# Attention over 32 images: a new prologue, group statistics by 32x32 transposes, and the low half of P of four tiles on GpSimd

**Profile.** How to read it: one execution, slowest core, us unless ns; L and a number is a source line. 1 busy time by engine, 2 the same in 40 slices (tenths; PEclk the granted TensorE clock), 3 DMA queues, 4 the chain that set the end, 5 groups by cost and what they waited for, 6 DMA issues and landing times.

```text
span 1726.7 us, 23432 instructions
## 1 busy us (share of the span) xinstructions
PE 1690.1 (98%) x8620; PEld 851.6 (49%) x8620; DVE 1273.0 (74%) x2722; ACT 855.1 (50%) x1221; POOL 257.6 (15%) x164
## 2 busy tenths in 40 slices
PE   4799999999999999999999999999999999999998
PEld 3355554555545555555455555555545545545544
DVE  5777777777777777777777777777777777777764
ACT  1555455554455554555554555554554554555542
POOL 0111011111111110111110111110111110111100
PEclk7999999999999999999999999999999999999999
DMA  2455655556655565554656554656555565455455
GB/s 79 98 109 124 135 105 128 110 127 130 131 103 111 126 128 128 130 110 104 131 130 125 112 131 99 135 127 130 108 129 106 128 129 135 104 118 120 99 110 110
DMA packets 560129, 204.21 MB, mean 118 GB/s; under 512 B 542352, under 2 KB 543632, under 8 KB 560016
## 3 DMA queue, kind: packets, MB, share of 16 engines
q1 hardware_dynamic: 560016, 202.71, 55.2%
HBM read 34.87 MB, written 33.55 MB: 40 GB/s over the span
## 4 chain that ended last, share of the span: by engine, by line
PE 95%; DVE 2%; DMA 1%; ACT 1%; issue 1%; SPq 0%; DVEq 0%; POOL 0%; POOLq 0%
PE ps_s L595 37%; PE ps_x L595 19%; PE ps_o L651 13%; PE ps_o L652 13%; PE ps_o L653 13%; DVE negmax L409 1%; DMA pb<-in_proj_b 0%; ACT prob L309 0%; PE ps_x L601 0%; DMA pt_lo<-p_lo 0%; DVE t_lo L391 0%; PE ps_o L674 0%; PE ps_x L607 0%; DVEq L365 0%; ACT t_hi L299 0%
## 5 line engine op out<-in xcount | busy, mean ns | idle before, releaser
L317 ACT ACTIVATE p_hi<-prob,inverse 128x1024 f16<-128x1024 f32 x256 | 293.9, 1148 | 375.5 <-DVE inverse L433 375.5
L309 ACT ACTIVATE prob<-ps_s,shift,unscale 128x1024 f32<-128x1024 f32 x256 | 308.4, 1205 | 292.5 <-DVE shift L422 292.5
L409 DVE TENSOR_REDUCE negmax<-ps_s 128x1 f32<-128x1024 f32 x256 | 312.8, 1222 | 129.2 <-PE ps_s L595 129.2
L595 PE MATMUL ps_s<-n_hi,t_hi 128*128 128x512 f16 x1024 | 389.3, 380 | 0.0
L595 PE MATMUL ps_s<-n_lo,t_hi 128*128 128x512 f16 x1024 | 389.1, 380 | 0.0
L595 PE MATMUL ps_s<-n_hi,t_lo 128*128 128x512 f16 x1024 | 389.1, 380 | 0.0
L651 PE MATMUL ps_o<-pt_hi,v_hi 128*128 128x512 f16 x1024 | 387.9, 379 | 1.2 <-DMA pt_lo<-p_lo 1.2
L653 PE MATMUL ps_o<-pt_hi,v_lo 128*128 128x512 f16 x1024 | 388.0, 379 | 0.0
L652 PE MATMUL ps_o<-pt_lo,v_hi 128*128 128x512 f16 x1024 | 388.0, 379 | 0.0
L438 DVE SCALAR_TENSOR_TENSOR p_lo<-prob,inverse,p_hi 128x1024 f16<-128x1024 f32 x256 | 327.8, 1280 | 1.2 <-ACT p_hi L317 1.2
L404 DVE TENSOR_SCALAR dquery<-ps_x,vecs,unscale 128x1 f32<-128x1 f32 x256 | 67.6, 264 | 162.8 <-ACT v_hi L304 162.8
(11 more groups left out here) (79 smaller groups left out, 1713.8 us busy)
## 6 DMA issues: line engine op xcount, KB each, us to landing
ximg<-in_x SPq DMA_DIRECT2D x32, 1024.0 KB, 5.7
out<-ximg SPq DMA_DIRECT2D x31, 1024.0 KB, 4.7
pt_hi<-p_hi SPq DMA_TRANSPOSE x256, 3.1
pt_lo<-p_lo SPq DMA_TRANSPOSE x256, 3.1
out<-ximg SPq DMA_DIRECT2D x2, 512.0 KB, 2.6
wqkv<-in_qkv_w SPq DMA_DIRECT2D x1, 768.0 KB, 4.7
wpt<-in_proj_w_t SPq DMA_DIRECT2D x1, 256.0 KB, 5.7
nb_<-in_norm_b SPq DMA_DIRECT2D x1, 128.0 KB, 5.6
```

The source lines that it names most:

```text
L309: nc.scalar.activation(prob[:, j, :], ps_s[g % 2][:, :], ACT.Exp, bias=shift[:, j:j + 1], scale=unscale[:, 0:1], accum_out=rowsum[:, j:j + ...
L317: nc.scalar.activation(p_hi[:, j, :], prob[:, j, :], ACT.Copy, scale=inverse[:, j:j + 1]).then_inc(phi_ready, 1)
L409: V.tensor_reduce(negmax[:, g % GT:g % GT + 1], ps_s[g % 2][:, :], AX.X, ALU.max, negate=True).then_inc(max_ready, 1)
L595: last = T.matmul(dst, lhs(k), rhs(k), start=(n == 1), stop=(n == 3 * chunks))
```

**Timings so far.**

| | before |
| --- | --- |
| time, median of 3 runs | 1725.89 us (1724.94 to 1727.73) |
| profiled execution: its time, its span | 1728.52 us, 1726.7 us |
| busy: TensorE, VectorE, ScalarE, GpSimd | 98%, 74%, 50%, 15% |
| TensorE busy in 0 to 15, 15 to 30, 30 to 45 us | 8.50, 3.76, 11.02 us |
| granted TensorE clock in the same stretches | 1.00, 0.50, 0.61 |
| TensorE busy in 45 to 60, 60 to 75, 75 to 90 us; in 90 to 1690 us | 14.09, 9.69, 11.44 us; all of it |
| TensorE's waits, 45 to 95 us | VectorE v_lo 3.1, chan 2.7, t_lo 1.7, var 0.8, GpSimd n_lo 1.4 us |
| TensorE's waits after 95 us | one, of 1.2 us, for the last transposes |
| f32 products in the prologue: M, W2, biases | 3.8, 3.2, 5.1 us |
| weights landed; first use of them with the norm's bias | 5.5 us; 6.97 us |
| one statistics instruction pair of VectorE (half an image's channels) | 1.28 us |
| tiny VectorE operation; GpSimd power | 0.16 us; 0.71 us |
| GpSimd tensor_scalar over 128x1024 f32, two of them | 2.22 us |

**Task.**

```python
# x: (32, 256, 32, 32) f32; 8 groups; EPS = 1e-5
xr = x.reshape(B, GROUPS, C // GROUPS, H, W)
mean = xr.mean(axis=(2, 3, 4), keepdims=True)
var = xr.var(axis=(2, 3, 4), keepdims=True)
h = ((xr - mean) * jax.lax.rsqrt(var + EPS)).reshape(B, C, H, W)
h = h * w[None, :, None, None] + b[None, :, None, None]
qkv = jnp.einsum('bchw,oc->bohw', h, qkv_w) + qkv_b[None, :, None, None]
q, k, v = jnp.split(qkv, 3, axis=1)          # q, v: (B, N, C), k: (B, C, N), N = 1024
attn = jax.nn.softmax(jnp.einsum('bqc,bck->bqk', q, k) * C ** (-0.5), axis=-1)
h = jnp.einsum('bqk,bkc->bqc', attn, v)      # back to (B, C, H, W)
return x + jnp.einsum('bchw,oc->bohw', h, proj_w) + proj_b[None, :, None, None]
```

**Modification.** Weights come in three transfers, on two queues, image 0 in two. M and W2 are made from weights scaled first, the biases lie beside M in PSUM, and the largest value over the partitions is found by a matmul (the values spread on a diagonal, times a matrix of ones) and a reduction. Of image 0 only 128 queries of T are made ahead of tile 0, the other 384 after its scores. Group statistics are made on VectorE alone: 32x32 transposes bring the 32 channels of a group into one row and back; the two small products of every image go. The statistics of image b + 1 are now made in slots 0, 1 and 2 of image b, its normalisation in slot 3. For tiles 0 to 3 the low half of P is made by GpSimd in two operations instead of one on VectorE.

```diff
-    T_AT = {0: (0, 0, 1), 2: (0, 1, 1), 4: (1, 0, 0), 6: (1, 1, 0)}
-    DEV_AT, MEANS_AT = 1, 7
-    STATS_AT = {5: 0, 6: 1}
-    NORMALISE_AT = 2
-    HIGH_AT = {2: 0, 3: 1}
+    T_AT = {1: (0, 0, 1), 2: (0, 1, 1), 5: (1, 0, 0), 6: (1, 1, 0)}
+    STATS_AT = {0: 0, 1: 1}
+    GROUP_AT = 2
+    NORMALISE_AT = 3
+    HIGH_AT = {3: 0, 4: 1}
     LOAD_AT = 1
+    POOL_LOW = (0, 1, 2, 3)
...
+            qkv_v = qkv_w.rearrange("(s p t) c -> p s (t c)", s=3, t=CK)
+            sp.dma_start(wqk[:, :, :].rearrange("p (s t) c -> p s (t c)", s=2), qkv_v[:, 0:2, :]).then_inc(wqk_loaded, 16)
+            for c in range(CK):
+                sp.dma_start(ximg[:, 0, c, :], x_v[0][:, c, :]).then_inc(x0_loaded[c], 16)
+            sp.dma_start(wv[:, :, :].rearrange("p t c -> p (t c)"), qkv_v[:, 2, :]).then_inc(wv_loaded, 16)
+            sp.dma_start(wpt[:, :, :].rearrange("p t c -> p (t c)"),
+                         proj_w_t.rearrange("(p t) c -> p (t c)", t=CK)).then_inc(projw_loaded, 16)
...
+            def probability_low(g):
+                j = g % GT
+                pool.wait_ge(phi_ready, g + 1)
+                G.tensor_scalar(prob[:, j, :], prob[:, j, :], inverse[:, j:j + 1], None, ALU.mult).then_inc(prob_scaled, 1)
+                pool.wait_ge(prob_scaled, POOL_LOW.index(g) + 1)
+                G.tensor_tensor(p_lo[:, j, :], prob[:, j, :], p_hi[:, j, :], ALU.subtract).then_inc(plo_pool, 1)
...
+            G.memset(mhalf[:, :], -0.5).then_inc(consts, 1)
+            pool.wait_ge(ones_ready, 1)
+            G.affine_select(ident[:, :], ones[:, :], [[-1, P]], ALU.is_equal, 0.0, base=0,
+                            channel_multiplier=1).then_inc(ident_ready, 1)
+            pool.wait_ge(wqk_loaded, 16)
+            pool.wait_ge(norm_loaded, 16)
+            nw_all = nwb[:, 0, :].unsqueeze(1).broadcast_to([P, CK, C])
+            G.tensor_tensor(wqs[:, :, :], wqk[:, 0:CK, :], nw_all, ALU.mult).then_inc(wqs_ready, 1)
+            pool.wait_ge(consts, 1)
             inverse_deviation(0)
...
-            nc.gpsimd.partition_all_reduce(top[:, :], amax[:, 0:2], P, bass.bass_isa.ReduceOp.max).then_inc(top_ready, 1)
+            at = slice(HALF, N)
+            pool.wait_ge(rstd_ready, 1)
+            for c in range(CK):
+                G.tensor_scalar(norm32[:, c, at], ximg[:, 0, c, at], wide_t[:, 0, 2 * c:2 * c + 1], rstd[:, c:c + 1],
+                                ALU.subtract, ALU.mult).then_inc(norm0[c][1], 1)
+            pool.wait_ge(wv_loaded, 16)
+            G.tensor_tensor(wvs[:, :, :], wv[:, :, :], nw_all, ALU.mult).then_inc(wvs_ready, 1)
+            c = CK - 1
+            pool.wait_ge(nhi0[c][1], 1)
+            G.tensor_tensor(n_lo[:, 0, c, at], norm32[:, c, at], n_hi[:, 0, c, at], ALU.subtract).then_inc(nlo0[c][1], 1)
+            probability_low(0)
+            inverse_deviation(1)
+            probability_low(1)
+            probability_low(2)
+            split_low(1, 0)
+            probability_low(3)
+            split_low(1, 1)
             add_bias(0)
...
+            add_bias(1)
+            for b in range(2, B):
...
+            nc.scalar.dma_start(cols[:, :], small).then_inc(small_loaded, 16)
+            nc.scalar.dma_start(nwb[:, :, :].rearrange("p s c -> p (s c)"),
+                                norm_wb.rearrange("(a c) -> a c", a=1).broadcast_to([P, 2 * C])).then_inc(norm_loaded, 16)
+            act.wait_ge(ones_ready, 1)
+            nc.scalar.activation(table[:, :], ones[:, 0:1], ACT.Exp)
+            for c in range(CK):
+                split_high0(c, 0)
+            act.wait_ge(factor_ready, 1)
             for k in range(CK):
...
+                nc.scalar.activation(m_hi[:, k, :], m_place(k), ACT.Copy, scale=factor[:, 0:1]).then_inc(mhi_ready, 1)
+            for c in reversed(range(CK)):
+                split_high0(c, 1)
+            act.wait_ge(piece_done, pieces["first",] + 1)
+            act.wait_ge(tbias_ready, 1)
             for m in range(CK):
...
+                last = nc.scalar.activation(t_hi[:, 0, m, 0:P], bank_of("first")[:, m * P:(m + 1) * P], ACT.Identity,
+                                            bias=tbias[:, m:m + 1])
+            last.then_inc(piece_hi, 1)
+            act.wait_ge(factor_ready, 2)
+            nc.scalar.activation(w2_hi[:, :, 0:C], w2_place, ACT.Copy, scale=factor[:, 1:2]).then_inc(w2hi_ready, 1)
             for g in range(SLOTS + 1):
                 b, i = divmod(g, QT)
                 if g < SLOTS:
                     v_high(b, i)
+                if g == 0:
+                    for m in range(CK):
+                        t_high(0, m, 0)
...
+                V.bn_aggr(chan[:, 2 * c:2 * c + 2], stats[:, c, :, :].rearrange("p h s -> p (h s)")).then_inc(gstep, 1)
+            def group_stats(b):
+                n = 6 * b + CK
+                dve.wait_ge(gstep, n)
+                V.transpose(chan_t[:, :], chan[:, :]).then_inc(gstep, 1)
+                dve.wait_ge(gstep, n + 1)
+                V.bn_stats(gstats[:, :], chan_t[:, :]).then_inc(gstep, 1)
+                dve.wait_ge(gstep, n + 2)
+                V.bn_aggr(grp[:, :], gstats[:, :]).then_inc(gstep, 1)
+                dve.wait_ge(gstep, n + 3)
+                V.tensor_copy(wide[:, :, :], grp[:, :].unsqueeze(2).broadcast_to([P, 2, 32])).then_inc(gstep, 1)
+                dve.wait_ge(gstep, n + 4)
+                V.transpose(wide_t[:, :, :].rearrange("p s f -> p (s f)"),
+                            wide[:, :, :].rearrange("p s f -> p (s f)")).then_inc(wide_ready, 1)
+                dve.wait_ge(wide_ready, b + 1)
+                V.scalar_tensor_tensor(out=var[:, :], in0=wide_t[:, 0, 1:2 * CK:2], scalar=EPS, in1=wide_t[:, 1, 0:2 * CK:2],
                                        op0=ALU.add, op1=ALU.add).then_inc(var_ready, 1)
...
+            def fold_bias(t, w):
+                V.scalar_tensor_tensor(out=prob[:, GT - 1, t % 4 * C:(t % 4 + 1) * C], in0=w, scalar=1.0, in1=nwb[:, 1, :], op0=ALU.mult, op1=ALU.mult,
+                                       accum_out=wsum[:, t:t + 1]).then_inc(dstep, 1)
+                steps[0] += 1
+            V.memset(ones[:, :], 1.0).then_inc(ones_ready, 1)
+            step(V.memset(chan[:, :], 0.0))
...
+            dve.wait_ge(wqk_loaded, 16)
+            dve.wait_ge(norm_loaded, 16)
+            V.tensor_tensor(wks[:, :, 0:C], wqk[:, CK:2 * CK, :], nwb[:, 0, :].unsqueeze(1).broadcast_to([P, CK, C]), ALU.mult)
+            for t in range(CK, 2 * CK):
+                fold_bias(t, wqk[:, t, :])
             settle()
...
+            V.scalar_tensor_tensor(out=wks[:, :, C:C + 1], in0=wsum[:, CK:2 * CK].unsqueeze(2), scalar=VEC,
+                                   in1=bsmall[:, CK:2 * CK].unsqueeze(2), op0=ALU.mult, op1=ALU.add).then_inc(wks_ready, 1)
+            for t in range(CK):
+                fold_bias(t, wqk[:, t, :])
             settle()
...
+            V.scalar_tensor_tensor(out=bq[:, :], in0=wsum[:, 0:CK], scalar=VEC, in1=bsmall[:, 0:CK], op0=ALU.mult,
+                                   op1=ALU.add).then_inc(bq_ready, 1)
+            dve.wait_ge(bq_ready, 1)
+            dve.wait_ge(wks_ready, 1)
+            V.tensor_tensor(bqk[:, :].unsqueeze(2), bq[:, :].unsqueeze(2), wks[:, :, C:C + 1], ALU.mult).then_inc(bqk_ready, 1)
             for c in range(CK):
                 channel_stats(0, c)
...
+            group_stats(0)
+            def largest(n, rows, done):
+                dve.wait_ge(done, 1)
+                step(V.tensor_reduce(amax[:, n:n + 1], rows, AX.X, ALU.max, apply_absolute_value=True))
+                settle()
...
+                V.tensor_scalar(spread[:, n, :], ident[:, :], amax[:, n:n + 1], None, ALU.mult).then_inc(spread_ready, 1)
+            def scale_from(n):
+                dve.wait_ge(top_done, n + 1)
+                step(V.tensor_reduce(top[:, n:n + 1], ps_o[n][:, 0:P], AX.X, ALU.max))
+                settle()
+                step(V.tensor_scalar(quarter[:, n:n + 1], top[:, n:n + 1], 1e-30, 1.0 / TOP, ALU.max, ALU.mult))
+                settle()
+                V.reciprocal(factor[:, n:n + 1], quarter[:, n:n + 1]).then_inc(factor_ready, 1)
+            def normal_low0(c, h):
+                dve.wait_ge(nhi0[c][h], 1)
+                at = slice(h * HALF, (h + 1) * HALF)
+                V.tensor_tensor(n_lo[:, 0, c, at], norm32[:, c, at], n_hi[:, 0, c, at], ALU.subtract).then_inc(nlo0[c][h], 1)
+            largest(0, ps_s[0][:, M_AT:T_COL + CK], m_done)
+            step(V.tensor_copy(raw[:, 0:CK + 1], ps_s[0][:, T_COL:T_COL + CK + 1]))
...
+            dve.wait_ge(rstd_ready, 1)
+            for c in range(CK):
+                V.tensor_scalar(norm32[:, c, 0:HALF], ximg[:, 0, c, 0:HALF], wide_t[:, 0, 2 * c:2 * c + 1], rstd[:, c:c + 1],
+                                ALU.subtract, ALU.mult).then_inc(norm0[c][0], 1)
+            scale_from(0)
+            dve.wait_ge(factor_ready, 1)
+            settle()
```

(202 more changed lines are left out.)

267 lines of the change are left out of this document (83 added, 184 removed).

**Outcome.** Change in run time: -0.87%.

The kernel after takes 1711.7 us (median of 4 runs, 1710.88 to 1712.49) beside 1726.81 us of the kernel before on the same chip: a ratio of 0.9913, 95% interval 0.9896 to 0.9931. It is 15.1 us faster, and lies above the predicted range of 1694 to 1709 us. The profiled executions, of 1726.7 and 1708.9 us span, differ by 17.8 us: the profiled execution of the kernel before took 1728.52 us, 1.7 us over its median, and that of the kernel after 1710.88 us, 0.8 us under its own.

What follows compares the result with a forecast made beforehand. The prediction took TensorE, busy 98% of the span, as the bound in most of the run. Gains of 15.5 + 1.5 + 8.3 = 25.3 us were to turn 1725.9 us into about 1701 us, range 1694 to 1709.

Steps and rivals of the forecast that it cites:

- the start: Up to the end of tile 0's scores: they end near 30 us instead of 45.79 us, 15.5 us earlier.
- the first tiles: From the end of tile 0's scores to the values product, 39.1 us before: 1.5 us taken off.
- The first queries and their low parts: In the start, after W2 at 22 or 24 us: ready by 25 us, ahead of tile 0's scores.
- the low clock: In the start, scores of tile 0: counted at 5.2 us.
- VectorE's low half of P ran beside the exponential: In the first tiles: this 1.28 us operation runs beside ScalarE's exponential, so moving it to GpSimd buys little.
- can hold TensorE: In the first tiles: GpSimd's n_lo, 2.13 us, queued behind two slow operations per tile, may delay TensorE; no cost given.
- The 2.7 us wait for the statistics of image 2: In the first tiles: statistics of image 2 leave this stretch, so TensorE no longer waits 2.7 us for them.
- The steady part: After 90 us: 59 group products leave TensorE, each moving the next matmul by 0.14 us, 8.3 us gained.
- the strongest way to a slower kernel: VectorE's dependent steps and later normalisation make TensorE wait about 1 us in each of 31 images: 1732 us; held unlikely.

**Why the prediction was wrong.**

The forecast was 1701 us, from 15.5 us gained at the start, 1.5 us in the first tiles and 8.3 us after them. Measured were 1711.7 us, 15.1 us less than the kernel before. In the profiles the three terms are 15.75 us gained, 6.03 us lost and 8.08 us gained, 17.8 us in all; the other 2.7 us lie between the profiled executions and the medians. Of the 25.3 us forecast, 7.5 are missing in the profiles, and all of them in the first tiles.

**The start: right in size, in part by luck.** The end of the scores of tile 0 was forecast near 30 us by adding the new steps one after the other, and came at 30.02 us, against 45.77 us before. Two steps were off and cancelled. The first queries and their low parts were to be ready at 25 us and were ready at 27.2 us, as GpSimd's half of the normalisation (4.22 us) and its scaling of the v weights held W2 until 21.8 us. The scores were taken at the low clock, 5.2 us, and took 2.76 us at the high one.

Read from the two chains of waits, 4.2 us are gained up to the end of the power that makes the inverse deviation of image 0 on GpSimd. Behind it 6.1 us are the GpSimd reduction with the silent gap of 5.74 us ahead of it, 4.6 us the T and V product that shrank to 128 queries of T, 3.6 us the statistics of image 1 with their group product, which no longer stand ahead of the scores, and 2.4 us the clock in the scores. Lost are 5.4 us: VectorE's steps from the scale to the low half of M (3.6 us) gave way to GpSimd's normalisation, the v weights and W2 (9.0 us). These pieces were not taken apart by runs. One was tested in the new order: with GpSimd's reduction over the partitions put back for the largest value of M alone, the kernel took 1724.5 us, 12.8 us more, for a 0.38 us operation with 5.5 us of silence ahead of it and 6.9 us behind it. The 12.8 us are what the reduction costs in the new order and no share of the gain: in the kernel before only the gap ahead was on the chain.

**The first tiles: wrong, and this is the step that failed.** The prediction took 1.5 us off, since VectorE's low half of P ran beside the exponential and moving it would bring little; that GpSimd's queue "can hold TensorE" was named, but given no price, so the four tiles' low halves on GpSimd stood in the sum at nothing. The stretch became 6.03 us longer. TensorE waited 7.25 us for n_lo of image 1, the low half of the normalised image that GpSimd makes behind the low halves of P of tiles 1 and 2, and then ran at half the clock for 5.4 us, which cost 2.8 us more. With the low half of P made by VectorE again for all tiles, and nothing else changed, the kernel took 1707.1 us, 4.6 us less (good to about 1 us), and this stretch 40.95 us instead of 45.41. So the part of the change that was to unload VectorE costs about 4.6 us; without it the time was still 6 us above the forecast.

Two things were not worked out. GpSimd's two operations take 5.0 to 6.0 us a tile, and before the stall 5.1 to 7.3 us pass from one tile's maximum to the next: GpSimd was busy for 24.8 of the 30 us from 45 to 75 us, just when image 1 needed it. And the work on GpSimd holds up VectorE: with the power for image 1 put behind the low half of tile 1 in GpSimd's queue TensorE waited only 0.6 us for n_lo, but VectorE's operations grew (the shift of the logits 0.93 us for 0.16, the two normalisations 2.35 for 1.53, one low half of P 3.17 for 1.28) and the time stayed at 1712.3 us. How much of the 4.6 us is the length of GpSimd's operations, and how much is this, no run separates.

**The rest of this stretch: off by 3 us, the cause not shown.** Even with the low halves back on VectorE the first tiles take 1.6 us more than before, not 1.5 us less. What follows is read from the traces and was not tested. The remaining 384 queries of T (1.96 us of TensorE), their halves, a bias sum and the statistics of image 1 now lie between tiles 0 and 1. The maximum of tile 1 begins 6.9 us after the scores of tile 0, against 5.1 us before. The 2.7 us wait for the statistics of image 2 did go, as forecast.

**The steady part: right.** 59 small matmuls for the group means, of 0.14 us each, were to give 8.3 us; the stretch is 8.08 us shorter. Putting 64 products of that size back added 8.6 us to the time, 0.14 us each. TensorE has no wait there in either kernel but the last one of 1.2 us, so the strongest way to a slower kernel that the prediction named, 1 us lost in each image to the new statistics on VectorE, did not come about.

**The main cause of the outcome.** The kernel is faster because the scores of tile 0 end 15.75 us earlier and because TensorE has no group products any more (8.1 us). The largest single piece of the start, as the chains show it, is the GpSimd reduction with the silent gap ahead of it (6.1 us; put back in the new order it costs 12.8 us). The kernel is less fast than forecast because the low halves of P of four tiles on GpSimd lengthen the first tiles (4.6 us when undone); another 3 us of that stretch stay without a tested cause.

**What to carry to other kernels.**

An idle engine is not a free one: before work is moved to it, price it there, ask what stands behind it in its queue and who waits for that, and which engine it slows meanwhile. Where TensorE is the bound, even a product of 0.14 us is worth moving when another engine can do it unseen; and a long stall of TensorE can cost more than its length: the 7.25 us here were followed by 5.4 us at half the clock, 2.8 us more, while waits of up to 2.3 us left the clock at 1.00 in the kernel without the GpSimd low halves, and a wait of 2.2 us in the kernel with the power moved was followed by matmuls at half the clock. A rare operation on GpSimd should be priced with the silence on both sides of it.

**What the runs showed of the hardware that was not expected.**

- GpSimd's reduction over the partitions leaves a gap on both sides: 5.5 to 5.8 us ahead, 6.9 to 7.0 us behind, in two kernels.
- GpSimd's multiplication of 128x1024 f32 by a column took 2.84 to 3.88 us each time, while its multiplication and addition over the same shape took 1.62 us on average. The longest began 0.05 us behind a low half of P on VectorE; 2.84 or 2.85 us came again and again, and why it is not 1.62 us stays unexplained.
- A VectorE operation on one element per partition (the shift) takes 0.93 us instead of 0.16 when it comes 0.19 us behind the start of GpSimd's multiplication (three times in the kernel with the power moved, once in the kernel after), and 0.16 us when it comes 1.5 or 1.8 us into one. VectorE's maximum over 1024 columns of PSUM does not change: 1.22 us, also beside GpSimd's n_lo.
- After 7.25 us without a matmul, TensorE ran at the lower clock level for 5.4 us (granted 0.51).
